# Adapter choice by gating rows of the up weights, in place of selecting weights

## The edit

The inner rows of all eight adapters (512 rows, four chunks of 128) are made from the activations before the choice is known: for the first half between its encoders and decoders, for the second half after its decoders and ahead of the total. They are copied with bias and ReLU to SBUF by ScalarE. After the choice, a column per chunk holds one or zero for each row; VectorE scales three chunks of the up weights by it and ScalarE two (the fifth chunk holds the eight adapters' up biases). The up product runs over all five chunks. The base bias is a product with a matrix of ones. One picking step is folded into another by an accumulated output, the warming ahead of down (30) is gone, and one of 6 stands ahead of up.

```diff
-WARM_NORM, WARM_ROOT, WARM_TOTAL, WARM_DOWN = 25, 15, 20, 30
+WARM_NORM, WARM_ROOT, WARM_TOTAL, WARM_UP = 25, 15, 20, 6
-DOWN = AR + 1
-PACK = DOWN + E
+PAIRS = NA * AR // P
+SCALED_BY = ("dve", "dve", "dve", "act", "act")
...
+def downs(p):
+    return [("down", p, c) for c in range(PAIRS)]
 def losses(x, p, made):
     each = 1 if p == NP - 1 else 2
-    return [*norm(x, p, made)] + [("enc", outs, p) for outs in sets(2, each)] + [("dec", outs, p) for outs in sets(NA, each)]
+    return ([*norm(x, p, made)] + [("enc", outs, p) for outs in sets(2, each)] + (downs(p) if p < NP - 1 else [])
+            + [("dec", outs, p) for outs in sets(NA, each)])
 def route(x):
-    return ([("total",)] + [("base", x, p) for p in range(NP)] + [("pick", n) for n in range(PICKS)]
-            + [("select", n, 0) for n in range(NA)] + [("selected", 0)] + [("down", p) for p in range(NP)]
-            + [("select", n, 1) for n in range(NA)] + [("selected", 1)])
+    return (downs(NP - 1) + [("total",)] + [("base", x, p) for p in range(NP)] + [("pick", n) for n in range(PICKS)]
+            + [("scaled", c) for c in (0, PAIRS, 1, PAIRS - 1, *range(2, PAIRS - 1))] + [("warm", WARM_UP)])
...
 # TensorE
-            def down(ev, p):
-                take(ev)
-                pe.wait_ge(adapter_ready, ev.c["selected"])
+            def down(ev, p, c):
+                take(ev)
+                pe.wait_ge(w_late, 16)
                 pe.wait_ge(*read(ev.last("turnx", p)))
-                pe.matmul(M(ev)[0:AR, 0:width(p)], SEL[:, 0, 0:AR], xnT[:, cols(p)], start=True, stop=True
-                          ).then_inc(filled, 1)
+                pe.matmul(M(ev)[:, 0:width(p)], w("down")[:, P * c:P * c + P], xnT[:, cols(p)], start=True, stop=True).then_inc(filled, 1)
 # base, in its loop over tiles
+                    pe.matmul(M(ev)[:, E * k:E * k + E], ones_f[:, :], w("b_base"), start=False, stop=False, skip_group_check=True)
 # up
-                for k, t in enumerate(range(*PARTS[p])):
-                    ins = pe.matmul(M(ev)[:, E * k:E * k + E], MID[:, P * t:P * t + P], SEL[:, 0, DOWN:PACK],
-                                    start=False, stop=True, skip_group_check=True)
+                for c in (0, 1, PAIRS, PAIRS - 1, *range(2, PAIRS - 1)):
+                    pe.wait_ge(scaled_by[SCALED_BY[c]], ev.last("scaled", c).c["scaled_" + SCALED_BY[c]])
+                    if c < PAIRS:
+                        pe.wait_ge(*read(ev.last("down", p, c)))
+                    for k, t in enumerate(range(*PARTS[p])):
+                        ins = pe.matmul(M(ev)[:, E * k:E * k + E], MIDS[:, c, P * t:P * t + P] if c < PAIRS else ones_f[:, :], UPS[:, c, :],
+                                        start=False, stop=True, skip_group_check=True)
...
 # ScalarE
-            def down(ev, p):
-                copy_out(ev, MID[0:AR, cols(p)], M(ev)[0:AR, 0:width(p)], ACT.Relu, bias=SEL[0:AR, 0, AR:DOWN])
+            def down(ev, p, c):
+                copy_out(ev, MIDS[:, c, cols(p)], M(ev)[:, 0:width(p)], ACT.Relu, bias=w("b_down")[:, c:c + 1])
+            def scaled(ev, c):
+                if SCALED_BY[c] == "act":
+                    act.wait_ge(dve_step, ev.last("pick", PICKS - 1).c["dve"])
+                    act.activation(UPS[:, c, :], w("up")[:, E * c:E * c + E], ACT.Copy, scale=hot[:, c:c + 1]).then_inc(scaled_by["act"], 1)
...
 # VectorE, pick
-                                                  op0=ALU.is_equal, op1=ALU.mult))
+                                                  op0=ALU.is_equal, op1=ALU.mult, accum_out=cid[:, 0:1]))
                 if n == 3:
-                    step(dve.tensor_reduce(cid[:, 0:1], picked, AX.X, ALU.add))
-                if n == 4:
-                    step(dve.tensor_scalar(hot, w("iota"), cid[:, 0:1], None, ALU.is_equal))
-            def select(ev, n, way):
-                sum_, src = SEL[:, n % 2, ways[way]], packs[:, n, ways[way]]
-                if n < 2:
-                    settle(ev, -n)
-                    step(dve.tensor_scalar(sum_, src, hot[:, n:n + 1], None, ALU.mult))
-                else:
-                    settle(ev, -1)
-                    step(dve.scalar_tensor_tensor(out=sum_, in0=src, scalar=hot[:, n:n + 1], in1=sum_,
-                                                  op0=ALU.mult, op1=ALU.add))
-            def selected(ev, way):
-                settle(ev)
-                dve.tensor_tensor(SEL[:, 0, ways[way]], SEL[:, 0, ways[way]], SEL[:, 1, ways[way]], ALU.add
-                                  ).then_inc(adapter_ready, 1)
+                    step(dve.tensor_scalar(hot[:, :], w("owner"), cid[:, 0:1], None, ALU.is_equal))
+            def scaled(ev, c):
+                if SCALED_BY[c] == "dve":
+                    settle(ev)
+                    dve.tensor_scalar(UPS[:, c, :], w("up")[:, E * c:E * c + E], hot[:, c:c + 1], None, ALU.mult).then_inc(scaled_by["dve"], 1)
```

More of the change, by code:

```diff
@@ L75 @@
     ("wq1", E), ("wk1", E), ("wv1", 64), ("wo1", E), ("bo1", E),
-    ("enc", NA * AH), ("b_enc", 2), ("dec", NA * E), ("b_dec", NA), ("pack", NA * PACK), ("w_base", E), ("iota", NA), ("rank", NA),
+    ("enc", NA * AH), ("b_enc", 2), ("dec", NA * E), ("b_dec", NA), ("down", NA * AR), ("b_down", PAIRS), ("up", (PAIRS + 1) * E), ("owner", PAIRS + 1), ("w_base", E), ("b_base", E), ("rank", NA),
     ("wq2", E), ("wk2", E), ("wv2", E), ("bq2", 1), ("bk2", 1), ("bv2", E), ("wo2", E), ("bo2", E),
@@ L97 @@
 TILES = [hi - lo for lo, hi in PARTS]
-STEPS_DVE = {"vmean": 1, "rstd": 1, "newton": 1, "a_out": 1, "renorm": 1, "bias": 1, "total": 1, "select": 1, "inverse": 2}
+STEPS_DVE = {"vmean": 1, "rstd": 1, "newton": 1, "a_out": 1, "renorm": 1, "bias": 1, "total": 1, "inverse": 2}
 SQUARED_BY = ("dve", "act")
-NEWTON, PICKS, TERN_STEPS = 2, 5, (6, 4)
+NEWTON, PICKS, TERN_STEPS = 2, 4, (6, 4)
 WARM_FIRST = (3, 1, 2)
@@ L143, in add @@
             counts += ("squared_" + squarer(args[0]),)
+        if kind == "scaled":
+            counts += ("scaled_" + SCALED_BY[args[0]],)
         if kind == "up":
@@ L260, in before @@
             return [("warm", WARM_INPUT)]
-        return [("warm", {("total",): WARM_TOTAL, ("down", 0): WARM_DOWN}[e])] if e in (("total",), ("down", 0)) else []
+        return [("warm", WARM_TOTAL)] if e == ("total",) else []
     return [f for e in events for f in before(e) + [e]]
@@ L554, in build @@
         sq = sb("sq", [P, 2, T // 2], BF16)
-        MID = sb("MID", [P, T])
-        SEL = sb("SEL", [P, 2, PACK])
+        MIDS = QH[:, 0, :, :].rearrange("p h i -> p (h i)").rearrange("p (c t) -> p c t", c=PAIRS)
+        UPS = sb("UPS", [P, PAIRS + 1, E])
+        hot = sb("hot", [P, PAIRS + 1])
         LP = sb("LP", [P, NP, NA])
-        ch = sb("ch", [P, 6, NA])
+        ch = sb("ch", [P, 5, NA])
         SB = ctx.enter_context(nc.psum_tensor("SB", [P, RING, 2 * BANK], F32))
@@ L586, in build @@
         squared = {by: sem(f"squared_{by}") for by in SQUARED_BY}
-        loss_part, loss_sum, adapter_ready, stored = (sem(n) for n in ("loss_part", "loss_sum", "adapter_ready", "stored"))
+        loss_part, loss_sum, stored = (sem(n) for n in ("loss_part", "loss_sum", "stored"))
+        scaled_by = {by: sem(f"scaled_{by}") for by in ("dve", "act")}
         def read(e):
@@ L794, in prep @@
                 pool.memset(ones_f[:, :], 1.0)
-                pool.memset(MID[:, :], 1.0)
                 pool.memset(AN[FULL][:, :, :], 0.0)
@@ L1168, in base @@
                 pe.wait_ge(*read(ev.last("turnx", p)))
+                pe.wait_ge(prep_pool, 2)
                 for k, t in enumerate(range(*PARTS[p])):
@@ L1171, in base @@
                               skip_group_check=True)
+                    pe.matmul(M(ev)[:, E * k:E * k + E], ones_f[:, :], w("b_base"), start=False, stop=False, skip_group_check=True)
             def up(ev, x_, p):
-                pe.wait_ge(*read(ev.last("down", p)))
-                pe.wait_ge(adapter_ready, ev.c["selected"])
-                pe.wait_ge(prep_pool, 2)
-                for k, t in enumerate(range(*PARTS[p])):
-                    ins = pe.matmul(M(ev)[:, E * k:E * k + E], MID[:, P * t:P * t + P], SEL[:, 0, DOWN:PACK],
-                                    start=False, stop=True, skip_group_check=True)
+                for c in (0, 1, PAIRS, PAIRS - 1, *range(2, PAIRS - 1)):
[5 more added lines that the diff above has]
+                                        start=False, stop=True, skip_group_check=True)
                 ins.then_inc(filled, 1)
@@ L1315, in _ @@
                   "prep_u": prep_u, "a_q": a_q, "a_k": a_k, "proj_q": proj_q, "proj_k": proj_k, "weigh": weigh, "unturn":
-                  unturn, "turnx": turnx, "hidden": hidden, "enc": enc, "dec": dec, "down": down})
+                  unturn, "turnx": turnx, "hidden": hidden, "enc": enc, "dec": dec, "down": down, "scaled": scaled})
         @block.vector
@@ L1593, in dec @@
                                   ).then_inc(drained[ev.bank], 1)
```

(38 more changed lines are left out.)

## What the kernel has to compute

```python
D, H, R, N = 128, 32, 64, 8
base = x @ W_base + b_base
h = relu(einsum('btd,ndh->nbth', x, W_enc) + b_enc)
recon = einsum('nbth,nhd->nbtd', h, W_dec) + b_dec
losses = mean((recon - x) ** 2, axis=(2, 3))        # one per adapter and batch row
adp = connected_idx[argmin(losses, axis=0)]
mid = relu(x @ W_down[adp] + b_down[adp])           # 128 -> 64
return base + mid @ W_up[adp] + b_up[adp]           # 64 -> 128
```

## Baseline

| | |
|---|---|
| time, median of 3 runs | 375.04 us (374.24 to 375.66) |
| profiled execution, its own time | 374.69 us |
| span of its slowest core | 372.9 us |
| TensorE matmul busy | 313.9 us (84% of the span) |
| VectorE busy | 230.3 us (62%) |
| ScalarE busy | 156.7 us (42%) |
| chain that ended last | PE 62%, DVE 15%, ACT 12%, issue 6% |

### Profiler output for the unedited kernel

The page is one execution under the profiler, slowest core; times in us unless marked ns, Lnnn a source line. Parts: engine busy times, 40 slices in busy tenths (PEclk is TensorE's granted clock), DMA queues, the critical chain, the costliest instruction groups (busy, mean ns, idle before and its releaser), DMA issues.

```text
span 372.9 us, 9768 instructions; the slowest of 8 cores (366.5 to 372.9 us)
## 1 busy us (share of the span) xinstructions
PE 313.9 (84%) x4083; PEld 260.6 (70%) x4083; DVE 230.3 (62%) x622; ACT 156.7 (42%) x356; POOL 39.6 (11%) x62
## 2 busy tenths in 40 slices
PE   8968677999999989878759998897887659997884
PEld 3757567999999878757647676775775637775763
DVE  3575842655554455742558888894568639886555
ACT  6544300433443442453205666565541205544640
POOL 4210004198003000001010000000000110000000
PEclk9999988999999999999978999999998969999999
DMA  6630247440040000012030000000000483000000
GB/s 137 170 141 2 78 114 168 117 111 6 4 114 2 2 2 2 2 30 58 2 84 3 3 2 4 2 2 0 2 3 0 104 170 69 4 2 2 0 2 29
DMA packets 12731, 16.26 MB, mean 44 GB/s; under 512 B 1472, under 2 KB 10560, under 8 KB 12176
## 3 DMA queue, kind: packets, MB, share of 16 engines
q1 hardware_dynamic: 11824, 13.63, 14.8%
q0 software_dynamic: 832, 1.97, 2.5%
q10 hardware_dynamic: 32, 0.04, 0.1%
HBM read 11.24 MB, written 4.39 MB: 42 GB/s over the span
## 4 chain that ended last, share of the span: by engine, by line
PE 62%; DVE 15%; ACT 12%; issue 6%; DMA 3%; SPq 1%; POOL 0%; DVEq 0%; ACTq 0%; POOLq 0%
PE SB L969 10%; PE MB L1082 9%; PE SB L1002 8%; PE SB L940 7%; ACT PT L1206 4%; PE SB L952 4%; DVE MX L1407 3%; PE TB L992 2%; PE TB L853 2%; PE SB L944 2%; ACT sq L1306 2%; PE TB L858 2%; PE SB L866 2%; DVE NM L1415 1%; PE SB L1148 1%
## 5 line engine op out<-in xcount | busy, mean ns | idle before, releaser
L1206 ACT ACTIVATE PT<-SB 128x512 f32<-128x512 f32 x156 | 84.8, 594 | 102.9 <-PE SB L1002 102.8
L1407 DVE TENSOR_REDUCE MX<-SB 128x128 bf16<-128x512 f32 (+3 forms) x122 | 100.1, 825 | 22.0 <-PE SB L940 10.1
L1415 DVE TENSOR_REDUCE NM<-TB 128x2 bf16<-128x256 bf16 (+2 forms) x83 | 38.7, 467 | 35.6 <-PE TB L992 35.1
L1002 PE MATMUL SB<-negident_b,NM 128*128 128x256 bf16 (+1 forms) x372 | 49.7, 261 | 6.4 <-DVE NM L1415 6.3
L969 PE MATMUL SB<-QH,W 128*128 128x128 f32 x320 | 48.4, 288 | 0.0
L940 PE MATMUL SB<-QO,KO 128*128 128x128 bf16 x368 | 35.1, 230 | 14.1 <-DMA QO<-slots_q 6.4
L940 PEld LDWEIGHTS SB<-QO,KO 128*128 128x128 bf16 x368 | 23.1, 101 | 27.1 <-issue 14.2
L969 PEld LDWEIGHTS SB<-QH,W 128*128 128x128 f32 x320 | 41.0, 194 | 0.0
L1002 PEld LDWEIGHTS SB<-negident_b,NM 128*128 128x128 bf16 x372 | 31.3, 99 | 13.3 <-DVE NM L1415 9.3
L1082 PE MATMUL MB<-PT,VO 128*16 128x128 f32 x1088 | 36.5, 274 | 1.8 <-DVE Krest L1479 0.8
L853 PE MATMUL TB<-ident_b 128*128 128x128 bf16 x479 | 32.3, 223 | 1.5 <-ACT rs L1221 1.5
(11 more groups left out here) (226 smaller groups left out, 411.9 us busy)
## 6 DMA issues: line engine op xcount, KB each, us to landing
QH<-q_scratch SPq DMA_DIRECT2D x3, 1024.0 KB, 8.0
W<-packed_dram SPq DMA_DIRECT2D x1, 1874.0 KB, 12.5
W<-packed_dram SPq DMA_DIRECT2D x1, 932.0 KB, 6.9
slots_k<-K SPq DMA_DIRECT2D x4, 192.0 KB, 3.1
slots_q<-Q SPq DMA_DIRECT2D x4, 192.0 KB, 3.2
PT<-packed_dram SPq DMA_DIRECT2D x1, 640.0 KB, 7.7
slots_k<-K SPq DMA_DIRECT2D x4, 128.0 KB, 2.7
slots_q<-Q SPq DMA_DIRECT2D x4, 128.0 KB, 3.6
```

The source lines that it names most:

```text
L1002: ins = pe.matmul(dst, NM[:, r, i:i + 1].broadcast_to([P, P]), negident_b[:, :].unsqueeze(1).broadcast_to([P, reps, P]), start=False, stop ...
L1206: act.activation(probs(a, 2 * it + hg)[:, t, h0:h0 + nh, i0:i0 + ni], slots(a, r)[:, t, :, :], ACT.Exp, scale=8.0 ** -0.5).then_inc(draine ...
L1407: ins = dve.tensor_reduce(dst, src, AX.X, ALU.max)
L1415: dve.tensor_reduce(NM[:, r, 0:q], TB[:, 0:P * q].rearrange("p (q j) -> p q j", q=q), AX.X, ALU.max).then_inc(rowmax_ready, 1)
```

## Timing with the edit

The edit cost 1.6% of the run time.

The changed kernel took 381.45 us (median of 4) against 375.12 us: 1.0162 times the kernel before, with a 95% interval of 1.0126 to 1.0198. The ratio is taken from undisturbed runs (one of the four took 395.01 us). The change costs about 6.1 us.

What follows compares the result with a forecast made beforehand. Bound by chains of dependent steps, TensorE and VectorE taking turns from the last loss to the store. 375.0 - 1.2 (first route) + 0.4 (last route) + 2.8 (first half's products in two attentions) = 377.0 us, range 373.8 to 379.8.

Steps and rivals of the forecast that it cites:

- The choice itself: Both routes, TensorE's work and the selection: first route about 1.2 us faster on the joint chain, last route 0.4 us slower.
- The terms of the sum: Routes: base 1.84 us, six warming products 0.4 us and ups 2.3 us per half, at 0.46 us for four passes.
- The last route: Last route: ups end near 367.8 and 370.1, where the second ended at 369.72; 0.4 us lost.
- eight passes ahead of the total: Between decoders and warming: second half's inner products cost about 1.8 us, moving the total from 362.31 to about 362.65.
- its slow ups: First route: ups of 1.03 us; if the denser work spares them, the time is less still than 374.2 us.
- The first half's products in the attentions: Late part of each attention: four products and four copies, about 0.45 us each; 1.4 us of 1.9 us counts, twice.
- The reasons given for that step: Late attentions: copies stand ahead of the squares on ScalarE, and with mostly one bank free products wait for copies.
- the four copies on ScalarE ahead of the squares: Late attentions: copies of about 0.45 us each precede the squares behind which the second half's logarithm waited until 351.88.
- each product waits for the copy before it: Late attentions: mostly one bank is free, so the first half's inner products alternate with their copies of about 0.45 us.
- The rival on the other side: Late attentions: idle slots hide products and copies whole, only the routes count, 374.2 us; faster by over 0.5% has 0.13.

## Review

### Why the prediction was wrong, and where it was right

The prediction said 377.0 us, in a range of 373.8 to 379.8, with slower as the likeliest side. The time was 381.45 us, 1.0162 times that of the kernel before: slower, as forecast, but outside the range.

**The main cause.** The four inner products that the change put behind the first half's encoders count in the scheduler's spacing of that chain. They moved the norm's transpose and the encoders to earlier places in TensorE's order, ahead of ready work and ahead of their inputs. With their scheduling weight set from one to zero, and all the arithmetic kept, the kernel took 0.998 times the time of the kernel before; with it at one, 1.0162 times. About half of the loss is the granted clock: in the last attention TensorE waited 2.7 us for the normalised rows, and on all eight cores its clock then fell from 2.4 to 1.2 GHz, on six within 0.8 us of the end of that wait and on two some 2.4 us later. On the six, the encoders took 2.07 us in place of 1.03 us. Filling that wait with unused products kept the clock at its upper level and brought the ratio to 1.0081. The weight alone is not the whole condition: four empty events of the same weight, with no inner product of the first half in the kernel, gave 1.0027; there the encoders met a free bank and the clock fell on three cores only. With the early placement and the products moved to the end it was 1.0123. The rest is waiting and work in both attentions at full clock.

**The choice itself: right but for small terms.** Predicted was that the first route gains 1.8 us for the first half and 0.9 us for the second; measured from the reduction that follows the total to the two sums, it gained 2.0 us and 1.2 us. The terms of the sum held: eight passes of a base took 0.9 us, and 40 passes of the ups 4.7 us (predicted 4.6 us). The last route was put at 0.4 us slower, most of it because eight passes ahead of the total would delay it by 0.35 us. They fell into TensorE's wait for the last squares and delayed it by 0.1 us, and the rest of that route came out 0.1 us faster. The prediction also held that it would end lower still if the first route were spared its slow ups. It was spared them (the clock fell there on seven cores before and on none after), but the 1.2 us already priced these ups at full clock, so there was nothing more to come.

**The first half's products in the attentions: the step that failed.** The four inner products and their copies were put at 1.9 us of work in the late part of each of the two attentions ahead of a route (from ScalarE's copy of the first half's attention to its copy of the second half's), of which 1.4 us would show, 2.8 us in all. Measured were 3.3 us in the middle attention and 6.9 us in the late part of the last (6.5 us over the whole of it). The price of the work was about right: placed in one block behind the encoders, the products made the two stretches 1.9 us and 1.6 us longer. Wrong was to add them as work to an order that otherwise stays. Three things came with them, and the prediction has none of them. The order changed: empty events with the same weight and none of these products cost 0.5% beside the kernel with neither. The rotation of banks changed: with the products left out and the old order, the last late part still took 16.7 us for 15.0 us, with TensorE waiting 1.25 us and 0.95 us for exponentials, since a route now takes seven banks and not five. And the clock fell, as said above.

**The reasons given for that step: one not seen, one in part.** The prediction feared the four copies on ScalarE ahead of the squares, behind which the second half's logarithm waits. From the second half's attention copy to that logarithm it took 5.5 us after and 6.1 us before; the copies were long done by then. It also held that each product waits for the copy before it, as mostly one bank is free. In the late part of the middle attention, where the clock was full throughout, there is one wait of 1.0 us at a product, and one of 0.56 us behind the last copy, at the transpose of the second half's attention. This is TensorE on core 4 there, in the changed kernel:

```profile
253.42 0.44 PE L873 MATMUL MB<-W,OS 128*128 128x128 f32 x2
254.85 0.70 PE L1170 MATMUL MB<-xnT,W 128*128 128x256 f32 x2 [1.00 <-DVE AN L1552]
...
262.27 0.44 PE L873 MATMUL SB<-W,AN 128*128 128x128 f32 x2 [0.56 <-ACT QH L1220]
```

The product shares the one free bank with the transposed attention and waits until VectorE has read that; it does not wait for a copy.

**The rival on the other side.** The prediction named a strongest way to be wrong downwards: idle slots hide the products and copies whole, which gives 374.2 us. As the change stands this is far off. With the scheduling weight of the products at zero the ratio of 0.998 means 374.4 us on the measure of the kernel before, but not for that reason: the products still cost 3.5 us there, and gains of 2.2 us in the routes and ahead of the totals pay for most of them.

**What stays open.** The stages of single executions add up to 8 us where the timed loss is 6.1 us. How much of the loss beside the clock is the encoders' bank and how much the stall was not separated, nor was the rotation of banks tested by itself. Why a stall of 2.7 us lowered the clock at once on some cores and not on others is not known from these runs.

### What to carry to other kernels

Where a scheduler spaces events by weights, new work in a chain moves everything else in that chain: print each engine's order before and after a change, and look for an instruction that has come ahead of ready work while its input is later. Where banks rotate, a changed count of takers gives every later event another bank, so look at what the first waits behind the change are for. And when work is added to a stretch of waits, read the granted clock of the stretch as well as its busy time; an idle stretch that can't be removed may be filled, but ahead of every wait that belongs to the next instruction, or the fill comes on top of the stall.

### What the runs showed of the hardware

Short waits already put TensorE's clock at stake, and not on every core alike. Three kernels have the same idle stretch of 2.72 us ahead of the first half's transpose: the changed one, the one with empty events in place of the first half's products, and the one with empty events and the products at the end. That makes 24 cores. On 11 of them the clock fell to the lower level within 0.8 us of its end. On the other 13 it went with what came next: where the encoders followed at once it stayed up (five cores), and where they waited another 1.0 us it fell, 1.2 to 2.4 us behind the stretch (eight cores). A wait of 1.0 us with the long stretch filled brought it down on none of eight. Shorter waits did it too on some cores: a wait of 1.25 us on 3 of 8 (the first half's products left out), waits of 1.20 and 0.77 us on 2 of 8 (their scheduling weight at zero), and waits of 1.20 and 0.53 us, in the kernel before, on none.

The same encoder products took 2.07 us at the lower level and 1.03 us at the upper one. The late part of the last attention took 21.9 us in the median, with the fall on all eight cores, and 19.4 us when unused products of 1.96 us in the idle stretch kept the clock up on all eight.
